# Point-cloud mixer kernel: sort from ten one-hot buffers, last mixer group peeled, second loop's linear result of both batches in one PSUM bank

### What does this kernel compute?

```python
# mixer, group g of 8: y = (decay*B.C)^T (dt*xs) + D*x ; z gate ; RMS norm over the group ; out += y @ out_w[g]
# point cloud (N = 1024 points, B = 2, four space-filling orders, window k = 10), twice:
keys = [_morton_key(q), _morton_key(qt), _hilbert_key(q), _hilbert_key(qt)]
sorted_idx = [jnp.argsort(kk, axis=1) for kk in keys]
neigh = gather(feats, window_inds)                      # in each order
gf = concat([broadcast(center), neigh - center])        # then interleaved by perm
x16 = x.astype(jnp.float16).astype(jnp.float32)
scores = einsum('bihd,bjhd->bhij', qh, qh) / sqrt(headdim)
out = einsum('bhij,bjhd->bihd', softmax(scores), qh)
fused = out @ W_lin.T + b_lin                           # then conv, instance norm, leaky relu, max over k
```

### What was edited?

One-hot matrices: ten buffers instead of four; the first ten of layer 1 are made in the experts' stage, and layer 2 sorts in reverse order, so that its first ten are those that layer 1 left. The weight products and the centres move from before the sort into it. Constants are made by GpSimd in the mixer; the zeros of `PT` come by DMA; the flag product on the sparse weights moves to the end of cloud layer 2, its load to the experts' stage; `w3` is loaded in the last stage. The first and last windows (`edges`) are copied inside the loop's start. In cloud layer 2 the linear result of both batches lies in one bank (480 columns, two banks in turn), and the three parts of the centre weights are stacked in two matrices of 128 rows, with the centres of each batch held in both halves (`both`). In the mixer `MT` holds one batch's 64 columns per row and its product is done per batch; the output projection is done in halves between the turnings; the last group is peeled, with the first half of its predecessor's output projection before the `MT` product and the second half behind it, and VectorE's `rank` and `after_out` in another order there. The tiles of the later stages lie in `ring` and `wt`.

```diff
@@ -509,41 +516,44 @@
...
+            def variance(g):
+
+                pe.wait_ge(s_sq, 3 * g + 3)
+                nc.tensor.matmul(ps[:, 4, 0:1], ysq[:, 0, :], ones[:, :], start=True, stop=True).then_inc(s_var, 1)
+
+            def out_projection(g, h, rows, before_h1=variance):
+
+                if h == 0:
                     pe.wait_ge(s_xup, 2 * g)
-                for h in range(2):
-                    pe.wait_ge(s_yn, 2 * g + h + 1)
-                    if h:
-                        pe.wait_ge(s_sq, 3 * g + 3)
-                        nc.tensor.matmul(ps[:, 4, 0:1], ysq[:, 0, :], ones[:, :], start=True, stop=True).then_inc(s_var, 1)
-                    pe.wait_ge(k.ring_in[4 + h], 16 * (g + 2 - h))
-                    for j in range(4 * h, 4 * h + 4):
-                        for c in range(2):
-                            mm = nc.tensor.matmul(ps[:, 6 + c, :], yn[:, j, :], k.ring[:, 16 + j, c * HALF:(c + 1) * HALF],
-                                                  start=j == 0, stop=j == GB - 1)
-                    mm.then_inc(s_out, 1)
+                pe.wait_ge(s_yn, 2 * g + h + 1)
+                if h and before_h1:
+                    before_h1(g)
+                pe.wait_ge(k.ring_in[4 + h], 16 * (g + 2 - h))
+                for j in range(4 * h, 4 * h + 4):
+                    for c in range(2):
+                        mm = nc.tensor.matmul(ps[:, 6 + c, :], rows[:, j, :], k.wt[:, j, c * HALF:(c + 1) * HALF],
+                                              start=j == 0, stop=j == GB - 1)
+                mm.then_inc(s_out, 1)
...
@@ -572,31 +582,40 @@
                                                       CT[:, gg, b * L:(b + 1) * L], start=True, stop=True)
                         mm.then_inc(s_gp, 1)
                 pe.wait_ge(s_dec, g + 1)
-                for j in range(GB):
-                    pe.wait_ge(s_silu, 2 * g + 4 + j // 4 + 1)
-                    mm = nc.tensor.transpose(ps[:, 2 + j // 4, j % 4 * P:(j % 4 + 1) * P], xsil[:, j, :], k.ident[:, :])
-                    if j % 4 == 3:
-                        mm.then_inc(s_xT, 1)
+                for h in range(2):
+                    pe.wait_ge(s_silu, 2 * g + 4 + h + 1)
+                    for j in range(4 * h, 4 * h + 4):
+                        mm = nc.tensor.transpose(ps[:, 2 + h, j % 4 * P:(j % 4 + 1) * P], xsil[:, j, :], k.ident[:, :])
+                    mm.then_inc(s_xT, 1)
+                    if not first and not final:
+                        out_projection(g - 1, h, yn)
+                if final:
+                    variance(g - 1)
+                    out_projection(g - 1, 0, yn)
                 if first:
                     pe.wait_ge(s_gm, 1)
-                else:
-                    out_projection(g - 1)
-                pe.wait_ge(s_M, 2 * g + 2)
+                pe.wait_ge(s_M, g + 1)
                 pe.wait_ge(s_xs, 2 * g + 2)
                 if not first:
                     pe.wait_ge(s_z, 8 * g)
                     pe.wait_ge(s_std, g)
+                nc.tensor.matmul(ps[0:HD, 4, 0:1], xs[:, 0:HD], ones[:, :], start=True, stop=True)
                 for h in range(GH):
-                    j = h // 2
-                    mm = nc.tensor.matmul(ps[h % 2 * HD:(h % 2 + 1) * HD, 4 + j // 4, j % 4 * T:(j % 4 + 1) * T],
-                                          xs[:, h * HD:(h + 1) * HD], MT[:, h, :], start=True, stop=True)
+                    for b in range(B):
+                        rows = slice(b * L, (b + 1) * L)
+                        mm = nc.tensor.matmul(ps[h % 2 * HD:(h % 2 + 1) * HD, 4 + b, h // 2 * L:(h // 2 + 1) * L],
+                                              xs[rows, h * HD:(h + 1) * HD], MT[rows, h, :], start=True, stop=True)
                 mm.then_inc(s_Y, 1)
-
-            pe.wait_ge(s_const, 10)
+                if final:
+                    out_projection(g - 1, 1, yn, None)
+
+            pe.wait_ge(s_const, 9)
             group(0, True)
-            with pe.Fori(1, NG) as g:
+            with pe.Fori(1, NG - 1) as g:
                 group(g, False)
-            out_projection(NG - 1)
+            group(NG - 1, False, True)
+            for h in range(2):
+                out_projection(NG - 1, h, xc)
             hold_clock(nc, k, 0, 2 * HOLD)
 
...
@@ -785,40 +805,42 @@
...
                 if first:
                     keys.transform(range(BITS - 4, BITS - 6, -1))
+                if final:
+                    rank(g - 1)
                 for h in range(2):
                     v.wait_ge(s_xT, 2 * g + h + 1)
                     vec.tensor_tensor(xs[:, h * HALF:(h + 1) * HALF].rearrange("p (a d) -> p a d", d=HD),
                                       ps[:, 2 + h, :].rearrange("p (a d) -> p a d", d=HD),
                                       fcopy(dt_tok[:, bass.ds(g * GH + 8 * h, 8)], [[1, 8], [0, HD]]), ALU.mult).then_inc(s_xs, 1)
-                if not first:
+                if not first and not final:
                     rank(g - 1)
                     after_out(g - 1)
                 v.wait_ge(s_Y, g + 1)
                 if not first:
                     v.wait_ge(s_y, 2 * g)
                 for j in range(GB):
-                    vec.scalar_tensor_tensor(out=z[:, j, :], in0=xsil[:, j, :], scalar=parg[:, j, CK + 1:CK + 2],
-                                             in1=ps[:, 4 + j // 4, j % 4 * T:(j % 4 + 1) * T], op0=ALU.mult, op1=ALU.add).then_inc(s_z, 1)
+                    by_batch = lambda x: x[:, j, :].rearrange("p (b l) -> p b l", b=B)
+                    vec.scalar_tensor_tensor(out=by_batch(z), in0=by_batch(xsil), scalar=parg[:, j, CK + 1:CK + 2],
+                                             in1=ps[:, 4:6, j * L:(j + 1) * L], op0=ALU.mult, op1=ALU.add).then_inc(s_z, 1)
 
             group(0, True)
             keys.transform(range(BITS - 6, 0, -1))
             keys.finish()
-            with v.Fori(1, NG) as g:
+            with v.Fori(1, NG - 1) as g:
                 group(g, False)
+            group(NG - 1, False, True)
             rank(NG - 1)
+            after_out(NG - 2)
             after_out(NG - 1)
             for half in range(2):
...
+            cloud_constants(nc, pool, k, k.cloud)
             with pool.Fori(1, NG - 1) as g:
                 scaled_steps(g + 1, False)
                 gated(g, False)
...
+            sp.dma_start(k.wt[:, :, :], dr["wt"]).then_inc(k.wt_in, 16)
 
...
+            def one_hots(js):
+                for j in js:
+                    vec.tensor_scalar(k.perm[:, perm_buffer(1, j), :], k.cloud.iota[:, :], k.rank[:, rank_column(1, j):rank_column(1, j) + 1], None, ALU.is_equal)
+
+            one_hots(range(0, 4))
...
+            one_hots(range(4, PERMS))
...
+        w3 = sb("w3", [P, MB, D])
...
+            sp.dma_start(w3[:, :, :], dr["w3"]).then_inc(k.w3_in, 16)
...
-PERMS = 4
+PERMS = 10
...
+def sort_order(layer, j):
+
+
+    j = j if layer == 1 else PRODUCTS - 1 - j
+    return j // (NM * NT), j // NT % NM, j % NT
+
+
+def rank_column(layer, j):
+
+    b, m, t = sort_order(layer, j)
+    return (m * B + b) * NT + t
+
+
+def perm_buffer(layer, j):
+
+    return (j if layer == 1 else PRODUCTS - 1 - j) % PERMS
+
+
...
+def cloud_constants(nc, pool, k, c):
+
+    gp = nc.gpsimd
+    for whole in (c.X[0], c.X[1], c.PP[0], c.PP[1], c.conv_d, c.blocks, c.f16, c.WC[0], c.WC[1]):
+        gp.memset(whole[(slice(None),) * len(whole.shape)], 0.0).then_inc(c.filled, 1)
...
+            if layer == 2:
+                sp.wait_ge(s_f16, f160 + 2)
+                for to in range(2):
+                    for b in range(B):
+                        sp.dma_start(c.both[to * C:(to + 1) * C, b, :], c.f16[b * C:(b + 1) * C, :]).then_inc(s_both, 16)
...
+                    mm.then_inc(s_ct, 1)
+
+            hold_clock(nc, k, 7, 2 * HOLD)
+            for i, (b, m) in enumerate(order):
+                if i >= 2:
+                    pe.wait_ge(s_row, row0 + i - 1)
+                for at in range(NT):
+                    j = i * NT + at
+                    t = sort_order(layer, j)[2]
+                    if i == 0 and at in (0, NT // 2):
+                        pe.wait_ge(s_wc, wc0 + (1 if at == 0 else 2))
+                    if j >= PERMS:
+                        pe.wait_ge(s_perm, perm0 + j - PERMS + 1)
+                    for pt in range(NT):
+                        for s in range(2):
+                            mm = nc.tensor.matmul(ps[:, (i + halves[0]) % 2, pt * C:(pt + 1) * C], c.perm[:, perm_buffer(layer, j), pt * P:(pt + 1) * P],
+                                                  c.spl[:, s, t, b * C:(b + 1) * C], start=at + pt + s == 0,
+                                                  stop=at == NT - 1 and pt == NT - 1 and s == 1)
+                    mm.then_inc(s_ord, 1)
+                if i == 0:
+                    weight_products()
+                if i in CENTRES_AFTER:
+                    centres(CENTRES_AFTER.index(i))
+                if i % NM == NM - 1:
```

(174 more changed lines are left out.)

329 lines of the change are left out of this document (124 added, 205 removed).

### What does the profiler show before the change?

The page is one execution under the profiler, slowest core; times in us unless marked ns, Lnnn a source line. Parts: engine busy times, 40 slices in busy tenths (PEclk is TensorE's granted clock), DMA queues, the critical chain, the costliest instruction groups (busy, mean ns, idle before and its releaser), DMA issues. The chain is left out here.

```text
span 1134.3 us, 38623 instructions
## 1 busy us (share of the span) xinstructions
PE 1028.5 (91%) x16197; PEld 807.4 (71%) x16197; DVE 824.6 (73%) x2000; ACT 437.6 (39%) x635; POOL 457.1 (40%) x423
## 2 busy tenths in 40 slices
PE   4699879999999999897489999997989999999898
PEld 1498858696886968355478776765977888786586
DVE  7699797756677665848876999975858888885510
ACT  6122212133121322103036777773247666663010
POOL 1101112021120201207618999981068888881000
PEclk9899989999999999898789999999989999999989
DMA  8996567886978770727002322231002222221420
GB/s 334 378 371 226 189 226 281 288 307 229 333 252 303 282 273 37 274 98 312 7 3 49 72 69 65 69 73 25 4 21 63 60 59 59 57 58 40 180 118 19
DMA packets 61126, 174.77 MB, mean 154 GB/s; under 512 B 15113, under 2 KB 15865, under 8 KB 60666
## 3 DMA queue, kind: packets, MB, share of 16 engines
q1 hardware_dynamic: 58618, 165.23, 42.8%
q0 software_dynamic: 2432, 8.42, 1.9%
HBM read 150.26 MB, written 0.56 MB: 133 GB/s over the span
## 5 line engine op out<-in xcount | busy, mean ns | idle before, releaser
L517 PEld LDWEIGHTS ps<-hT,ring 128*128 128x128 f32 x2320 | 262.0, 193 | 4.6 <-issue 3.4
L517 PE MATMUL ps<-hT,ring 128*128 128x128 f32 x2320 | 262.5, 276 | 0.8 <-DVE hT L126 0.8
L1703 POOL TENSOR_TENSOR X<-sortedT,centreT 128x960 f16 (+2 forms) x86 | 159.2, 1853 | 74.5 <-ACT sortedT L1443 74.5
L544 PE MATMUL ps<-ring,y_n 128*128 128x512 f32 x256 | 116.6, 610 | 4.9 <-issue 4.9
L875 POOL TENSOR_TENSOR y_y<-y_z,sgate 128x512 f32<-128x512 f32 x16 | 20.0, 1265 | 234.3 <-DVE y_z L813 234.3
L1721 POOL TENSOR_TENSOR S<-S,den 128x480 f32<-128x480 f32 x86 | 85.4, 992 | 38.7 <-DVE den L1597 38.7
L1728 POOL TENSOR_TENSOR PP<-S,PP 128x480 f16<-128x480 f32 x86 | 96.6, 1123 | 3.5 <-ACT PP L1465 3.5
L1362 PE MATMUL ps<-PT,perm 128*64 128x120 f16 x2752 | 95.5, 220 | 2.6 <-DMA PT<-P_turned 1.2
L544 PEld LDWEIGHTS ps<-ring,y_n 128*128 128x128 f32 x256 | 48.9, 196 | 60.8 <-issue 60.8
L1362 PEld LDWEIGHTS ps<-PT,perm 128*64 128x64 f16 x2752 | 81.9, 110 | 13.8 <-DMA PT<-P_turned 2.6
L1528 DVE TENSOR_SCALAR perm<-iota,rank 128x1024 f16<-128x1024 f16 x128 | 82.5, 672 | 11.2 <-PE ps L1299 11.1
(11 more groups left out here) (318 smaller groups left out, 1650.9 us busy)
## 6 DMA issues: line engine op xcount, KB each, us to landing
ring<-in_w_in SPq DMA_DIRECT2D x36, 2048.0 KB, 9.2
ring<-in_w_out SPq DMA_DIRECT2D x16, 2048.0 KB, 7.8
PT<-P_turned SPq DMA_DIRECT2D x344, 64.0 KB, 2.0
ctx_chunks<-in_ctx SPq DMA_DIRECT2D x8, 1024.0 KB, 6.3
w<-in_w SPq DMA_DIRECT2D x8, 1024.0 KB, 12.1
krow<-keys_scratch POOLq DMA_DIRECT2D x8, 512.0 KB, 7.8
mchunk<-in_mask_t POOLq DMA_DIRECT2D x8, 512.0 KB, 9.1
ring<-in_base_w SPq DMA_DIRECT2D x1, 4096.0 KB, 12.5
```

What stands on the lines that cost most here:

```text
L517: mm = nc.tensor.matmul(ps[:, bank, j * T:(j + 1) * T], k.ring[:, slot + j, kc * P:(kc + 1) * P], k.hT[:, kc, :], start=kc == 0, stop=kc = ...
L544: mm = nc.tensor.matmul(ps[:, 6 + c, :], yn[:, j, :], k.ring[:, 16 + j, c * HALF:(c + 1) * HALF], start=j == 0, stop=j == GB - 1)
L1703: ins = gp.tensor_tensor(fcopy(c.X[u][:, 0, 0:1], full(cnt)), fcopy(c.fsT[:, 0, bass.ds(it * STEP, 1)], trio(start, cnt, 1)), fcopy(c.fTr[ ...
```

### What were the times without the change?

| what | us |
|---|---|
| time, median of 3 runs (1132.0 to 1135.3) | 1134.27 |
| the profiled execution's own time | 1136.27 |
| span of its trace | 1134.3 |
| TensorE busy (matmul) | 1028.5 (91%) |
| VectorE, ScalarE, GpSimd busy | 824.6, 437.6, 457.1 |
| mixer: one steady group, from one `MT` product to the next (416.16 to 464.38) | 48.2 |
| mixer: end of the last update of `x` | 489.7 |
| cloud layer 1: last turning of the normed state ends, first scores begin | 518.6, 589.0 |
| cloud layer 2: the same two | 780.0, 828.9 |
| cloud layer 2: one steady step, last steps | 4.6, 3.7 |
| last stage: product with `w3` begins | 1117.2 |

### What did the forecast say?

TensorE was taken to set the end almost everywhere, standing idle mainly in the first sort. Terms of -22, -1, -2, -11, +8, +2 and +1 summed to -25, so 1109 us, range 1094 to 1122.

### Did it help?

Run time went down by 2.9%.

The changed kernel takes 1099.67 us (median of 4 runs, 1098.71 to 1105.29) against 1134.62 us before: a ratio of 0.9706, 95% interval 0.967 to 0.9743. It is faster by 2.9%, about 35 us.

A forecast was written before the change was run, and what follows sets the result against it.

The forecast's parts named there:

- with GpSimd quiet the sort takes 48 us, minus 22: First sort, layer 1: with GpSimd quiet and ten one-hots ready, only TensorE's own work remains, 48 us instead of 71.
- the second sort already runs so, minus 1: Second sort, layer 2: already at TensorE's own pace (49 us); only a lost load wait saves 1 us.
- one-hots cost three times what TensorE needs: First sort before the change: 15 one-hots cost VectorE 21.57 us, three times TensorE's need, beside GpSimd's 14.24 us weight product.
- second loop minus 11: Layer 2's loop: linear passes take 1.67 us instead of 1.89, 9 us over 43 steps, plus two in draining steps.
- edges later, minus 2: Start of the loops: copying the edges later saves 2 us.
- the mixer's end plus 8: Mixer's end: last output projection waits for an x update made after the last rank; x at 498 instead of 489.7.
- steady mixer groups plus 2, constants plus 1: Steady groups: 0.8 us gap goes, later rank delays evacuations, plus 2 in all; constants and one-hots elsewhere, plus 1.
- The rival: Late rank stalls six steady groups by 4 us each, one-hots stay slow beside other work: 1140 us; slower given 0.05.

### Why was the prediction right about the direction and short on the size?

It forecast 1109 us in a range of 1094 to 1122; measured were 1099.67. The sum was 10 us short, and it was made of terms that missed both ways: by the spans, some 23 us in the kernel's favour and some 13 against. That the total came so near is in part luck.

**The main cause.** The kernel is faster mainly because the first of the two sorts no longer works beside GpSimd: of 35.6 us of span, 27.0 were saved in that sort. Most of it is one instruction. GpSimd's product of the flags with the 128 x 8192 weights lasts 14.2 us; beside it one VectorE one-hot lasted 14.2 us instead of 0.48, and TensorE waited 13.4 us; behind the wait its granted clock was 0.50 for 3.5 us, and 224 products took 8.95 us instead of 6.6. With only this instruction moved, in the kernel before, with its four buffers, the time fell by 15 us (1135.08 to 1120.02) and this sort by 15.7. With GpSimd's flag product and zeros put back in the changed kernel, the time rose by 20.6 us in spite of ten buffers, 13.4 of them in this sort and 5.8 ahead of it, where the zeros hold back the norm.

The remaining 11 us of this sort are read from the traces alone, against the kernel with only that instruction moved: 4.6 us of waits for the first one-hots, four of which took 9.8 us beside GpSimd's constants; 2.1 in the products behind those waits, again at a granted clock of 0.50 for a while; 1.3 in the wait for a load of weights; 2.2 in the centres and 2.1 in the first differences, as told below; and 0.9 in weight products and turnings. Matmuls on a constant at the sort's start take 2.1 us of it back.

**Step: "with GpSimd quiet the sort takes 48 us, minus 22".** The mechanism was right, the size too small: 43.4 us. The rest of TensorE's work was taken as it was in the kernel before. The centres take 3.5 us in four pieces inside the sort, against 6.3 when they stood ahead of it and waited for ScalarE to empty two banks; the first differences, made batch by batch as they land, cost 0.2 us of wait instead of 2.3.

**Step: "the second sort already runs so, minus 1".** It took 6.0 us less. The same two terms act there (centres 2.1, first differences 2.1); 1 us comes from starting the sort at once instead of waiting for a load and multiplying weights, and 0.6 from the turnings, which now take their banks in turn. That a stage keeps TensorE busy did not mean that its order cost nothing.

**Step: "one-hots cost three times what TensorE needs".** A misreading with no harm to the sum. The group of 15 in 21.57 us was a mean over one blocked instruction of 14.2 us and 14 of half a microsecond. The same misreading, made again for the experiment with GpSimd's work back, gave 8 us where 20.6 were measured.

**Step: "second loop minus 11".** It was 4.6. The linear products save 0.12 us a step, not 0.22: a busy time of 1.89 us was set against a rate of 7.11/16 us, but from start to the next operation it was 1.82 before and 1.70 after. That makes 5 us. The draining steps give 2.3, near the 2 that were forecast. And 2.4 us were given back in the loop's start, where VectorE's small copies of the edges stood behind GpSimd; with the copies before the loop these came back (26.2 to 23.4 us). The step "edges later, minus 2" gave nothing in layer 1 (24.4 us from first scores to first linear product in both kernels) and had the wrong sign in layer 2 (23.9 to 26.2).

**Step: "the mixer's end plus 8".** Right in mechanism and direction; it cost 12.3 us. TensorE's waits in this stretch are 14.6 and 2.5 us instead of one of 4.9, which makes the 12.3; as the groups ahead had gained 9.7 us, the last update of `x` ended at 492.3 us, only 2.7 later than before. The last output projection waited 14.6 us for an update of `x` that VectorE made behind the last rank. With the two calls in the other order and nothing else changed, the kernel took 1088.76 us instead of 1099.67 and the wait was 1.6 us.

**Step: "steady mixer groups plus 2, constants plus 1".** The steady groups were even (192.9 to 192.1 us for four): the gap of 0.77 us went and one of 0.93 us came, the evacuation as forecast, while the product with `MT` fell from 1.97 to 1.16 us. What was missed is the start, 8.9 us faster. By the traces (no run isolates it): 1.5 us ahead of group 0's decay product, 3.1 us from that product to the end of the one with `MT`, which took 3.10 us before and 1.16 after, and 8.2 us in group 1, where TensorE had waited 1.3 and 5.9 us for the two halves of the silu; one wait of 1.8 us is left, as the silu comes 6.6 us earlier and half an output projection stands ahead of its turning. 4.0 us of this were given back ahead of group 2, whose decays waited 3.99 us for GpSimd, then busy with 15.8 us of constants: the constants cost that, not 1. The rival, that the late rank stalls each steady group by 4 us and the one-hots stay slow, did not come: the new gap is 0.93 us a group, and TensorE waits for no one-hot.

What VectorE does beside GpSimd fits what the Trainium skill states, in "SBUF — State Buffer", section "Who interferes with whom": the pair of ports that VectorE and GpSimd share is an exclusive lock held for a whole instruction, taken by VectorE's copies and `tensor_scalar` in their two-port modes, while a reduction never contends. By that rule a one-hot stands still and does not slow down; the trace agrees (a one-hot of 14,218 ns beside a product of 14.24 us). It also agrees on the harmless place of the product: behind the loop of layer 2, the reductions and statistics from PSUM and a transpose ran at their usual time beside it. VectorE's timeline of the changed kernel, with the product on GpSimd from 995.49 for 14.02 us:

```profile
997.21 0.70 DVE L1703 STREAM_TRANSPOSE P_turned<-PP 128x512 f32<-128x512 f32 x1
999.78 0.73 DVE L1670 BATCH_NORM_STATS2 stats<-ps 128x6 f32<-128x240 f32 x2 [1.87 <-PE ps L1499]
1000.43 0.64 DVE L1676 TENSOR_REDUCE ring<-ps 128x48 f32<-128x480 f32 x1
```

### What carries over to other kernels?

Look for long single GpSimd instructions beside VectorE's fast forms (`tensor_scalar`, copy): here the cost was nearly their whole length once (13.4 us of wait for 14.2), and a few buffers did not bridge it; put them beside reductions or work from PSUM. Before taking a mean from a group, ask for its longest: one blocked instruction looks like a slow group. When the last turn of a loop is peeled, read for each engine what its in-order queue has ahead of the one operation that others wait for; here one call in the wrong place cost 11 us, beside the 35 that the change gave.

### What did the hardware show that was not expected?

- One one-hot of 0.48 us lasted 14.2 us beside one GpSimd instruction of 14.2 us; with GpSimd's work put back beside the sort, ten buffers in place of four shortened TensorE's wait for it only from 13.12 to 10.32 us.
- Behind that wait in the kernel before (13.35 us) TensorE's granted clock was 0.50 for 3.5 us, and 224 products took 8.95 us; at the rate of 512 in 15.10 us they would have taken 6.6.
- Three of ten small VectorE copies (16 to 28 elements, 0.16 us) lasted 1.04, 1.91 and 1.16 us, each until the GpSimd instruction beside it had ended (of 0.99, 1.87 and 1.10 us), so ten small operations cost about 5 us.
- 64 products of 64 x 64 on 64 rows (the state product per batch) took 1.16 us, 32 of 128 rows and 128 columns, half of whose values were zeros, 1.97 us.
